# One slot per hand-over in hops 1 to 5 of a graph network, residual rows added on VectorE, owners' rows summed on TensorE

## The edit

Lags: within hops 1 to 5 each step that hands a buffer to another engine gets a lag of its own, so a job is in flight for up to 16 slots where it was 9. The steps of a group's softmax have ten lags where they had six, and nine slots lie between a group and its first post where there were four. Buffers: xin has 10 slots for 5, xst 4 for 3, yr 6 for 3, and the outputs of hop 5 get buffers of their own. Residuals: for D1 and D2 jobs TensorE no longer multiplies xT by R1 or by the centring matrix into psY, and for P2, P4 and P5 it no longer adds xin by the identity; VectorE adds xin to gst or to psY and writes yr. The normalization reads yr; where a row has 132 columns it is four instructions for one, which add the bias row as well, in hop 0 too. Owners' rows: in hops 2 and 4 VectorE no longer adds own to gat; TensorE multiplies both by the selection and sums them in psT. Copies: gst of D1 goes from VectorE to ScalarE, and so does xT of D2. Output jobs: D3's normalization becomes a job of its own (DO), which loads its rows again; 38 of the 98 run in hop 5. Jobs: in hops 1 to 4 posts and dense jobs alternate evenly where posts came in blocks. Scatters in hop 5 begin 28 gathers behind where it was 18, and the first of them waits for all DO jobs to be stored.

```diff
-D2_SPLIT, D3_SPLIT = 49, 28
+D2_SPLIT, D3_SPLIT, OUT_SPLIT = 49, 28, 60
+SCATTER_LAG = 28
+OWN_SUMS = (2, 4)
+DEPTH, AHEAD_OF_POST = 16, 9
 D_F, D_INDEX, D_WT, D_VCOL, D_R, D_LAST = 4, 6, 7, 8, 9, 10
 PE_LAST = 9
-XIN, OWN, XST, GST, S8, G4 = 5, 4, 3, 3, 4, 2
-NX, NH, NYR = 5, 3, 3
+XIN, OWN, XST, GST, S8, G4 = 10, 4, 4, 3, 4, 2
+NX, NH, NYR, NOUT = 5, 3, 6, 4
...
-T_LAG = {"D1": 2, "D2": 2, "D3": 2, **{p: 2 for p in EDGE_KINDS}}
-H_LAG = {"D1": 3, "D2": 3, "P1": 3, "P3": 3}
-Y_LAG = {kind: 4 for kind in T_LAG}
-E_LAG = {"D1": 5, "D2": 5, "D3": 5, "P1": 5, "P3": 5}
-Z_LAG = {"D1": 5, "D2": 5}
-A_LAG = {"D3": 4}
-Q_LAG = {kind: 5 for kind in ("D1", "D2", "D3", "P2", "P4", "P5")}
-R_LAG = {kind: 6 for kind in Q_LAG}
-X_STORE_LAG = {kind: 7 for kind in ("D1", "D2", "D3", "P2", "P4")}
-G_STORE_LAG = {kind: 6 for kind in E_LAG}
-SD_LAG = {"P1": 5, "P2": 7, "P3": 5}
+HIDDEN = ("D1", "D2", "P1", "P3")
+T_LAG = {kind: 2 for kind in ("D1", "D2", "D3") + EDGE_KINDS}
+X_LAG = {kind: 3 for kind in T_LAG}
+H_LAG = {kind: 4 for kind in HIDDEN}
+F_LAG = {kind: 5 for kind in HIDDEN}
+Y_LAG = {kind: 6 if kind in HIDDEN else 4 for kind in T_LAG}
+E_LAG = {kind: Y_LAG[kind] + 1 for kind in HIDDEN + ("D3",)}
+A_LAG = {"D1": E_LAG["D1"] + 1, "D2": E_LAG["D2"] + 1, "DO": 2, **{p: Y_LAG[p] + 1 for p in ("P2", "P4", "P5")}}
+Q_LAG = {kind: lag + 1 for kind, lag in A_LAG.items()}
+R_LAG = {kind: lag + 2 for kind, lag in A_LAG.items()}
+L_LAG = {kind: lag + 3 for kind, lag in A_LAG.items()}
+N_LAG = {kind: lag + 4 for kind, lag in A_LAG.items()}
+X_STORE_LAG = {kind: N_LAG[kind] + 1 for kind in ("D1", "D2", "DO", "P2", "P4")}
+G_STORE_LAG = {kind: lag + 1 for kind, lag in E_LAG.items()}
+SD_LAG = {"P1": E_LAG["P1"] + 1, "P2": N_LAG["P2"] + 1, "P3": E_LAG["P3"] + 1}
+T2_LAG, X2_LAG, Y2_LAG, E4_LAG, G4_STORE_LAG = ({"P4": N_LAG["P4"] + i} for i in range(1, 6))
+C_LAG = {kind: 1 for kind in EDGE_KINDS}
+GROUP_LAG = dict(edges=1, scores=2, maxima=3, exp=4, totals=5, ln=6, logs=7, exp2=8, weights=9, columns=10)
+LAGS = dict(c=C_LAG, c0=C_LAG, c1=C_LAG, sf=C_LAG, t=T_LAG, ht=X_LAG, x=X_LAG, xd=X_LAG, h=H_LAG, g=F_LAG, y=Y_LAG,
+            e=E_LAG, ed=E_LAG, aw=A_LAG, q=Q_LAG, r=R_LAG, l1=L_LAG, l=L_LAG, n=N_LAG, sd=SD_LAG, t2=T2_LAG, x2=X2_LAG,
+            y2=Y2_LAG, e4=E4_LAG, gd={}, ga={}, gp={})
 HALVES = {"D1": 2, "P1": 2, "D2": 1, "P3": 1}
 
-DVE_XT = ("D1", "D2", "D3")
-DVE_E = ("D1",)
+DVE_XT = ("D1", "D3")
...
+def mixed_evenly(a, b):
+
+    out, at = [], 0
+    for n, job in enumerate(a):
+        upto = len(b) * (n + 1) // len(a)
+        out += b[at:upto] + [job]
+        at = upto
+    return out + list(b[at:])
+
+
 def window_jobs(k, dense, ahead=0):
 
     out, carried, at = [], [], 0
-    spans = [GROUPS[g] for g in range(len(GROUPS) - 2)] + [0, 0]
+    spans = [GROUPS[g] for g in range(len(GROUPS) - 2)] + [5, 5]
     spans[0] += ahead
+    if k == 5:
+        spans = [1, 1] + [0] * (len(GROUPS) - 2)
     for g, size in enumerate(GROUPS):
         upto = round(len(dense) * sum(spans[:g + 1]) / sum(spans))
-        between = in_blocks(carried, dense[at:upto])
+        between = (in_blocks if k == 5 else mixed_evenly)(carried, dense[at:upto])
         at = upto
-        after = between[-4:]
-        out += between[:len(between) - len(after)] + [("G", g)] + after + [("-", 0)] * (4 - len(after))
+        after = between[-AHEAD_OF_POST:]
+        out += between[:len(between) - len(after)] + [("G", g)] + after + [("-", 0)] * (AHEAD_OF_POST - len(after))
         carried = [(f"P{k}", c) for c in range(GROUP_AT[g], GROUP_AT[g + 1])]
...
-             3: [("D2", c) for c in nodes[D2_SPLIT:]] + [("D3", c) for c in nodes[:D3_SPLIT]],
-             4: [("D3", c) for c in nodes[D3_SPLIT:]], 5: []}
+             3: [("D2", c) for c in nodes[D2_SPLIT:]] + [(kind, c) for c in nodes[:D3_SPLIT] for kind in ("D3", "DO")],
+             4: [(kind, c) for c in nodes[D3_SPLIT:OUT_SPLIT] for kind in ("D3", "DO")]
+             + [("D3", c) for c in nodes[OUT_SPLIT:]],
+             5: [("DO", c) for c in nodes[OUT_SPLIT:]]}
...
+                        settle_kind(pool, name, "n", "DO")
+                        stored(pool, name, "xst")
                     wait(pool, S["n"], plan.seen(name, "n", j))
                     for u in range(MR):
                         nc.gpsimd.indirect_dma_start(out=out, out_offset=at_row(scat_i, MR * c + u),
-                                                     in_=xrows(s, P)[:, u, :], in_offset=None,
+                                                     in_=outs[:, s, u, :], in_offset=None,
...
+                        for step in ("c0", "c1") if k in OWN_SUMS else ("c",):
+                            wait(pe, S[step], plan.seen(name, step, j))
                         wait(pe, S["sf"], plan.seen(name, "sf", j))
                         for u in range(MR):
-                            last = mm(bank[:, P * u:P * u + P], gat[:, gm(c) + u, 0:P], sel[:, buf(name, "sel", j), u, :],
-                                      start=True, stop=True)
+                            o = bank[:, P * u:P * u + P]
+                            if k in OWN_SUMS:
+                                mm(o, own[:, plan.slot(name, "own", j), u, 0:P], chosen[:, u, :], start=True, stop=False)
+                            last = mm(o, gat[:, gm(c) + u, 0:P], chosen[:, u, :], start=k not in OWN_SUMS, stop=True)
...
                         fold, wide = (R1, ROW) if kind == "P2" else (cen, P)
                         turned_out(j)
-                        filled(pe, name, "xin", j)
-                        own_rows = rows132(plan.slot(name, "xin", j))
                         for u in range(MR):
-                            o = yrow(bank, u, wide)
-                            mm(o, turnedx[:, P * u:P * u + P], fold[:, 0:wide], start=True, stop=False)
-                            last = mm(o, ident[:], own_rows[:, u, 0:wide], start=False, stop=True)
+                            last = mm(yrow(bank, u, wide), turnedx[:, P * u:P * u + P], fold[:, 0:wide], start=True,
+                                      stop=True)
                     last.then_inc(S["y"], 1)
-
-                def residual(j):
-                    kind, c = jobs[j]
-                    bank = psY[buf(name, "psY", j)]
-                    res, wide = (R1, ROW) if kind == "D1" else (cen, P)
-                    step = "ed" if kind in DVE_E else "e"
-                    wait(pe, S[step], plan.seen(name, step, j))
-                    for u in range(MR):
-                        last = mm(yrow(bank, u, hi=wide), xT[:, buf(name, "xT", j), P * u:P * u + P], res[:],
-                                  start=False, stop=True, skip_group_check=True)
-                    last.then_inc(S["z"], 1)
...
-                vec.tensor_tensor(pairs(xrows(slot, pitch or d)[:, :, 0:d]), source,
-                                  pairs(rstd[:, j % 4, :, :]).to_broadcast([P, 2, 2, d]), ALU.mult
-                                  ).then_inc(S["n"], 1)
+                left(dve, name, "xst", j)
+                if j >= XST:
+                    wait(dve, S["sd"], max(plan.seen(name, "sd", i) for i in range(j - XST + 1)))
+                for u in range(MR):
+                    last = vec.scalar_tensor_tensor(out=xrows(slot)[:, u, :], in0=yrow(bank, u), scalar=rstd[:, j % 4, u, :],
+                                                    in1=BB1[:], op0=ALU.mult, op1=ALU.add)
+                last.then_inc(S["n"], 1)
...
-                    pitch = P if kind in ("D3", "P5") else ROW
+                    to = outs[:, plan.slot(name, ring, j), :, :] if kind == "P5" else xrows(
+                        plan.slot(name, ring, j), P if kind == "DO" else ROW)
                     wide = ROW if kind in ("D1", "P2") else P
-                    if kind == "D3":
-                        source = pairs(yr[:, buf(name, "yr", j), :, :])
+                    rows = yr[:, buf(name, "yr", j), :, :]
+                    scale = rstd[:, buf(name, "rstd", j), :, :]
+                    if wide == ROW:
+                        for u in range(MR):
+                            last = vec.scalar_tensor_tensor(out=to[:, u, :], in0=rows[:, u, :], scalar=scale[:, u, :],
+                                                            in1=BB2[:], op0=ALU.mult, op1=ALU.add)
+                        last.then_inc(S["n"], 1)
                     else:
-                        source = ycols(psY[buf(name, "psY", j)], ROW if kind in ("D1", "D2", "P2") else P)
-                    vec.tensor_tensor(pairs(xrows(plan.slot(name, ring, j), pitch)[:, :, 0:wide]), source[:, :, :, 0:wide],
-                                      pairs(rstd[:, buf(name, "rstd", j), :, :]).to_broadcast([P, 2, 2, wide]), ALU.mult
-                                      ).then_inc(S["n"], 1)
+                        vec.tensor_tensor(pairs(to[:, :, 0:P]), pairs(rows)[:, :, :, 0:P],
```

(98 more changed lines are left out.)

250 lines of the change are left out of this document (123 added, 127 removed).

## What the kernel has to compute

```python
x = _layernorm(x + _L0_gnn_ref(x, edge_attr_128, src, dst, ...))   # sum over edges, two dense layers, leaky ReLU
x = _layernorm(x + _L1_gnn_ref(x, edge_index, ...))                # GAT 128 -> 256, ReLU, GAT 256 -> 128, self loops
x = _layernorm(x + _L2_gnn_ref(x, edge_index, ...))                # GAT 128 -> 128, ReLU, GAT 128 -> 128, self loops
x = _layernorm(x + _L3_gnn_ref(x, edge_index, ...))                # GAT, 4 heads of 32, no self loops

def _gat_layer(x, src, dst, W, a_src, a_dst, b, n_nodes):
    h = x @ W
    e = leaky_relu((h @ a_src)[src] + (h @ a_dst)[dst], 0.2)
    alpha = exp(e - segment_max(e, dst)[dst])
    alpha = alpha / segment_sum(alpha, dst)[dst]
    return segment_sum(alpha[:, None] * h[src], dst) + b
```

## Where the time went without the edit

| | value |
|---|---|
| time, median of 3 | 3640.15 us (3639.1 to 3647.22) |
| the profiled execution: its own time | 3644.34 us |
| the profiled execution: span | 3642.5 us, 53865 instructions |
| mean granted TensorE clock | 0.888 of full speed |
| busy: TensorE | 2676.3 us, 73% |
| busy: VectorE | 2037.5 us, 56% |
| busy: ScalarE | 1658.5 us, 46% |
| busy: GpSimd | 2009.3 us, 55% |
| DMA | 614.48 MB, mean 169 GB/s |

### Profiler output for the unedited kernel

How to read it: one execution, slowest core, us unless ns; L and a number is a source line. 1 busy time by engine, 2 the same in 40 slices (tenths; PEclk the granted TensorE clock), 3 DMA queues, 4 the chain that set the end, 5 groups by cost and what they waited for, 6 DMA issues and landing times.

```text
span 3642.5 us, 53865 instructions
## 1 busy us (share of the span) xinstructions
PE 2676.3 (73%) x17150; PEld 2220.4 (61%) x17150; DVE 2037.5 (56%) x3760; ACT 1658.5 (46%) x4088; POOL 2009.3 (55%) x1992
## 2 busy tenths in 40 slices
PE   0899998799996999588876887764676665254554
PEld 0777777678885777366665666644566664244444
DVE  2676766555554555366675566866666654332344
ACT  0455555445553666255553566643544442122222
POOL 4577777777777760376402755107633001777774
PEclk9999999899998999799997999987988887566676
DMA  4677777585555664278763877847776652333221
GB/s 42 180 204 207 206 198 178 136 150 168 169 168 156 194 186 134 80 245 257 235 204 117 252 239 240 265 128 240 248 221 224 202 175 77 73 79 80 77 80 34
DMA packets 430021, 614.48 MB, mean 169 GB/s; under 512 B 114418, under 2 KB 178900, under 8 KB 429742
## 3 DMA queue, kind: packets, MB, share of 16 engines
q1 hardware_dynamic: 366254, 508.15, 44.9%
q0 software_dynamic: 63488, 102.89, 13.0%
HBM read 333.10 MB, written 281.22 MB: 169 GB/s over the span
## 4 chain that ended last, share of the span: by engine, by line
PE 27%; POOL 25%; DVE 17%; issue 15%; ACT 9%; DMA 3%; SPq 3%; DVEq 0%; POOLq 0%; ACTq 0%
POOL gat L897 9%; POOL src_row L880 5%; POOL out L907 5%; PE psH L1066 4%; PE psT L1048 3%; PE psY L1108 3%; PE psY L1097 3%; DVE ss L1805 3%; POOL node_map L802 3%; PE psY L1085 2%; PE psY L1098 2%; POOL own L828 2%; DVE xst L1825 2%; ACT sq L1414 2%; POOL gat L821 2%
## 5 line engine op out<-in xcount | busy, mean ns | idle before, releaser
L897 POOL DMA_INDIRECT gat<-table_g,src_row x588 | 600.2, 1021 | 354.2 <-issue 174.9
L1805 DVE TENSOR_REDUCE ss<-sq 128x4 f32<-128x512 f32 x441 | 300.8, 682 | 485.4 <-ACT sq L1414 483.0
L897 POOL DMA_INDIRECT gat<-table_x,src_row x392 | 406.4, 1037 | 197.6 <-issue 116.4
L1066 PE MATMUL psH<-xT,w 128*128 128x512 f32 x882 | 437.9, 606 | 0.3
L1420 ACT ACTIVATE lnv<-ss,bcol 128x4 f32<-128x4 f32 x441 | 131.1, 297 | 648.6 <-DVE ss L1805 648.6
L1478 ACT ACTIVATE hT<-psH,bcol 128x512 f32<-128x512 f32 x441 | 301.9, 687 | 216.1 <-PE psH L1066 200.5
L1048 PE MATMUL psT<-sel,gat 128*128 128x128 f32 x1960 | 299.3, 302 | 133.7 <-DVE gat L1847 77.6
L1097 PE MATMUL psY<-cen,xT 128*128 128x128 f32 x784 | 211.7, 363 | 226.0 <-DVE xst L1825 226.0
L1825 DVE TENSOR_TENSOR xst<-psY,rstd 128x512 f32<-128x512 f32 (+1 forms) x343 | 237.0, 691 | 239.7 <-DMA out<-xst,scat_i 223.7
L1048 PEld LDWEIGHTS psT<-sel,gat 128*128 128x128 f32 x1960 | 269.4, 213 | 160.9 <-issue 93.9
L1097 PEld LDWEIGHTS psY<-cen,xT 128*128 128x128 f32 x784 | 167.5, 264 | 240.8 <-DVE xst L1825 240.4
(11 more groups left out here) (355 smaller groups left out, 6029.5 us busy)
## 6 DMA issues: line engine op xcount, KB each, us to landing
table_x<-xst SPq DMA_DIRECT2D x441, 264.0 KB
xin<-table_x SPq DMA_DIRECT2D x441, 264.0 KB
table_g<-gst SPq DMA_DIRECT2D x392, 264.0 KB
own<-table_x SPq DMA_DIRECT2D x98, 264.0 KB, 3.7
own<-table_g SPq DMA_DIRECT2D x98, 264.0 KB, 4.5
xin<-in_x SPq DMA_DIRECT2D x97, 256.0 KB
out<-xst SPq DMA_DIRECT2D x97, 256.0 KB
sel<-sel_d SPq DMA_DIRECT2D x245, 64.0 KB
```

The source lines that it names most:

```text
L897: nc.gpsimd.indirect_dma_start(out=gat[:, gm(c) + u, :], out_offset=None, in_=table[GATHER[k]], in_offset=at_row(src_row, MR * c + u)).the ...
L1066: mm(psH[:, buf(name, "psH", j, "", half), :], W1[layer[kind]][:, half, :], xT[:, buf(name, "xT", j), :], start=True, stop=True).then_inc( ...
L1805: vec.tensor_reduce(ss[:, buf(name, "ss", j), :, :], sq[:, buf(name, "sq", j), :, :], AX.X, ALU.add).then_inc(S["r"], 1)
```

## Forecast, written ahead of the run

It took TensorE to bound hop 1, no saturated engine hops 2 to 4 (the order of hand-overs costs time there), and GpSimd hop 5. Sum: 3640 - 80 - 60 - 45 - 80 + 25 = 3400 us, range 3280 to 3530.

## On the chip

Change in run time: -5.7%.

| | before | after |
|---|---|---|
| time, median of 4 | 3643.68 us (3639.1 to 3650.09) | 3435.21 us (3432.26 to 3439.55) |
| the profiled execution: its own time | 3644.34 us | 3432.26 us |
| the profiled execution: span | 3642.5 us | 3430.5 us |
| ratio | | 0.9428 (95% interval 0.9408 to 0.9447) |
| busy: TensorE, VectorE | 2676.3, 2037.5 us | 2370.6, 2166.2 us |

The account below looks back on a forecast made before the run.

Parts of the forecast that it names:

- Hop 1, to lose 80 us: Hop 1, bound by TensorE: D1's residual matmuls leave it, 105 us for 98 jobs, of which 80 us was counted.
- Hop 2, to lose 60 us: Hop 2, no engine saturated: a slot for each hand-over was to take 60 us off.
- nearly even: P2 and P4 jobs: the residual leaves TensorE but the owners' sum comes to it, so its work hardly changes.
- VectorE stay below TensorE: VectorE gets an addition of about 0.69 us a job, loses copies and passes, and stays less busy than TensorE.
- Hop 3, to lose 45 us: Hop 3: a slot for each hand-over, 49 residuals (52 us of TensorE) given up, 28 more loads; 45 us less.
- Hop 4, to lose 80 us: Hop 4: 80 us less, as 38 output jobs leave it for hop 5.
- read no engine as saturated: Hops 2 to 4: TensorE 301 to 371 us, VectorE 257 to 307 in 400 to 470, DMA engines 68 to 72% busy.
- Hop 5, GpSimd's 509 us to stay: Hop 5: GpSimd bounds it with about 509 of 540 us, which stay while the output jobs run beside its gathers.
- The 15 us for a longer drain: Added with hop 5: 15 us more because 16 slots take longer to drain.
- the 10 us for hop 0: Hop 0: 10 us more because the normalization becomes four instructions a job.
- The strongest way to be slower: First scatter waits for 38 output jobs, hops 2 to 4 give nothing, deeper slots cost 20 us a hop: about 3700 us.

## Afterwards

### Why the prediction held, and where its terms missed

The main cause: a slot of its own for each hand-over. With every other part of the change kept, and only the lags and the order of steps in a slot put back as they were, the kernel took 3660.51 us, 1.0034 of the kernel before (1.0017 to 1.005). The kernel with the whole change took 3435.21, so the slots carry some 225 us, and the rest of the change together gives nothing in net without them. Over hop 4, ScalarE's waits for VectorE's sums went from 148.3 us to 1.6, and with slots shared they were 100.8. Three other parts, taken out one at a time with the slots in place, cost 36 us (output jobs moved to hop 5), 34 us (even mixing in hops 3 and 4) and 28 us (owners' rows on TensorE). With the 225 us this is more than the 208 of the whole change, so the parts depend on each other and do not add up. Not tried: the lags of their own in the kernel before, the lags of jobs apart from those of the softmax, and the larger buffers by themselves.

- The forecast was 3400 us (3280 to 3530) and the time 3435.21. That it came so close is luck: the terms of hops 1 and 4 were off by 96 and 89 us, one each way, and cancelled.
- **Hop 1, to lose 80 us because TensorE's residual products (105 us) go: failed, it took 16 us more (731.3 to 747.6).** TensorE did get less to do: 684.47 us busy in 732 before, 625.57 in 747 after. But the forecast knew that GpSimd's gathers end near 1350 us and took this for a bound on the end only. The gathers also have a start, at 1095 us, behind 196 indirect DMAs for row numbers, and the first group waited 108.2 us for one where it had waited 31.3. With the group moved behind 84 D1 jobs in place of 68, the wait was 51.9 us and hop 1 took 719.8 us. So a part of the saving lies in where the group stands. Later groups then waited 38.6 us for gathers, so GpSimd holds more of it; how much of the rest is its stream was not tried.
- **Hop 2, to lose 60 us by slots of their own: lost 63.8.** The mechanism and the size were right: with slots shared in the old order it took 465.2 us and with slots of their own 410.3. The sum of the owners' rows on TensorE was called nearly even there, and what it spares VectorE got no price: with the rows added on VectorE again, hop 2 took 431.5 us and the kernel 3463.4. The forecast also had VectorE stay below TensorE; in hop 2 it did not, with 311.69 us busy against 284.42 in 411 us.
- **Hop 3, to lose 45 us: lost 21.6.** The slots gave 62.8 us here, but with the slots shared the other parts had cost 41.2 (474.4 to 515.6), and the forecast had no such cost; which part it was, was not tried.
- **Hop 4, to lose 80 us because 38 output jobs leave it: lost 169.4, and for more reasons.** The size was off and the reason incomplete. With the jobs back in hop 4 it took 524.8 us, 61.7 more. With the slots shared it took 561.3 us, 98.2 more. With posts in blocks it took 480.4, 17.3 more. So the slots, to which the forecast gave no part of this hop, are its largest term. These do not add up exactly, since the limit changes under them: in the changed kernel the DMA engines are 93% busy at 309 GB/s for 350 us, so in that stretch order alone can give little more (in the first 50 us of the hop their share is 0.38). The forecast read no engine as saturated and did not say how far it was to the next limit.
- **Hop 5, GpSimd's 509 us to stay: failed, the hop took 34.3 us more (549.3 to 583.6).** That GpSimd bounds the hop was right, and the output jobs (DO) do run while it gathers. But they are not free to it: 398 instructions took 442.92 us in the changed kernel and some 404 before. The 196 gathers of the hop took 1156 ns each in the mean where they had taken 977, which is 35 us. While the DO jobs run, a gather took 1302 ns; with all output jobs moved to hops 3 and 4 it took 977 ns in a stretch like it, 1021 over the hop, and hop 5 took 554.6 us. What goes with a slow gather is a VectorE addition or product with both inputs in SBUF (1182 ns beside one, 946 beside a copy or a reduction, see the last section), and two of the three VectorE instructions of an output job are of that kind. Groups of instructions, GpSimd in its gathers of hop 5, changed kernel 2890 to 2990 us, then the kernel with no output job in the hop, 2960 to 3060 us:

```profile
L935 POOL DMA_INDIRECT gat<-table_g,src_row x63 | 82.0, 1302 | 19.2 <-issue 19.2
```

```profile
L935 POOL DMA_INDIRECT gat<-table_g,src_row x79 | 77.2, 977 | 24.1 <-issue 24.1
```

- Moving 38 output jobs still pays: 61.7 us off hop 4 for 29.0 on hop 5.
- The 15 us for a longer drain and the 10 us for hop 0: hop 0 took 768.0 us for 768.5, so its four instructions a job cost nothing that shows. The drain was not measured by itself.
- TensorE's clock had no term. Its mean granted clock fell from 0.888 to 0.857 of full speed, and in hop 1 from 0.97 to 0.91: from 1050 to 1100 us TensorE had nothing to do, and the granted clock there was 0.50, the lower of its two levels (1.2 of 2.4 GHz). What this cost was not separated.
- The strongest way to be slower, first scatter held by the output jobs and hops 2 to 4 with no gain: neither came. GpSimd's scatters waited 1.2 us in all for VectorE's rows. From 2890 to 3390 us GpSimd was busy 38.5 to 40.9 of every 50 us, and its issue time of 0.3 us an instruction fills the rest.

### What to carry to other kernels

Where no engine is saturated and engines run in-order lists, look in the timeline for a job that crosses engines several times within one round; giving each crossing its own round was worth 6% here, and the work moved between engines and hops was worth nothing in net until that was done. An order inside a round and its lags belong together: with lags that share slots, the order made for separate ones cost 265 us against the old order (one lag of the posts differed too). Look also at what moved work does beside an engine that bounds the stage: VectorE had time to spare in hop 5, and still GpSimd was slower beside its additions. Before pricing a saving in a stage, find the next limit, and for a stream that feeds it take its start as well as its end.

### What the runs showed of the hardware

- The DMA engines kept 0.97 busy at 325 GB/s in 264 KB transfers and gathers together, and 20 MB more in such a hop cost 61.7 us (20 MB by 61.7 us is 324 GB/s).
- An indirect DMA costs GpSimd more time beside VectorE instructions that read both inputs from SBUF, not beside a busy VectorE or busy DMA engines as such. Each kernel has 1176 indirect DMAs that fetch row numbers or rows from hop 1 on. Sorted by what VectorE did during each (one kind for over 0.3 us, others for under 0.05 us), their mean times are:

| beside it on VectorE | kernel before | changed kernel |
|---|---|---|
| nothing | 947 ns (335) | 949 ns (301) |
| copies, reductions and other instructions with one tensor input | 944 ns (214) | 946 ns (91) |
| additions and products (TENSOR_TENSOR) with one input in PSUM | 946 ns (31) | none |
| additions and products with both inputs in SBUF | 1353 ns (76) | 1182 ns (147) |

  By stretches of the changed kernel one sees it less clearly: 1302 ns with VectorE 85% busy and DMA at 238 GB/s, 1243 ns in hop 2 with 89% and 286, 1068 ns in hop 4 with 78% and 325; and 977 ns with 45% and 93 in hop 5 of the kernel without output jobs there. Changed kernel, groups of instructions in 2890 to 2990 us (hop 5), and GpSimd's in 2480 to 2580 us (hop 4):

```profile
L1866 DVE TENSOR_TENSOR xst<-yr,rstd 128x512 f32<-128x512 f32 x32 | 21.6, 674 | 0.0
L1916 DVE TENSOR_TENSOR yr<-xin,bb 128x512 f32<-128x512 f32 x28 | 18.8, 672 | 0.0
```

```profile
L935 POOL DMA_INDIRECT gat<-table_g,src_row x74 | 79.0, 1068 | 22.6 <-issue 22.6
```

  Timeline of the changed kernel in hop 5, gathers beside such instructions and then beside none:

```profile
2870.09 0.68 DVE L1916 TENSOR_TENSOR yr<-xin,bb 128x512 f32<-128x512 f32 x1
2870.10 1.49 POOL L935 DMA_INDIRECT gat<-table_g,src_row  x1 [0.30 <-issue]
...
2873.69 0.95 POOL L935 DMA_INDIRECT gat<-table_g,src_row  x1 [0.30 <-issue]
```

  The Trainium skill, "SBUF — State Buffer", section Who interferes with whom, says that a VectorE instruction with two SBUF inputs contends with a GpSimd instruction that reads SBUF, and that one with at most one SBUF input, outside its faster two-port modes, does not. The traces agree: 1182 and 1353 ns for the first, 944 to 946 for the second. No run here changed VectorE's operands alone. The additions yr<-xin,gst and the scalings xst<-yr,rstd are of the first kind; in the kernel before, TensorE did such an addition, and such a scaling read PSUM.
